# Three query parts in the second attention layer, and another order in the last stage

### What is the reference?

```python
x = x + L0_xattn(layernorm(x), ctx)             # cross attention with biases
x = x + L0_ffn(layernorm(x))                    # two of eight experts per token
x = x + L1_xattn(layernorm(x), ctx, mask)       # 16 heads of 16, masked
x = x + L1_ffn(layernorm(x))

def L1_ffn(x):                                  # w1: 1024 x 256, w2: 256 x 1024
    h = act_quant(x) @ weight_quant(w1).T       # per token to 8 bits; ternary weights
    h = depthwise_conv1d(h, conv_w, conv_b)     # three taps along the tokens
    h = silu(h)
    return act_quant(h) @ weight_quant(w2).T
```

### What was edited?

In the second attention layer the query parts are batches 0 to 1, 2 to 4 and 5 to 7 instead of two halves (the statistics before were made for batches 0 to 2, 3 and 4 to 7). The first part is padded with zeros to 256 columns. The weight transposes `fw` 3 and 4 stand behind the first transposes of x, and 5 to 7 in steps 1 and 2; the values of batch 1 move from step -1 to step 0; batches 2 to 7 are combined in steps -1, 0, 1, 3, 8 and 10. GpSimd gathers two batches before the statistics of the first part instead of four. In the last stage GpSimd normalizes and quantizes batch 7 in place of VectorE, `lower` moves to step 5, `hr` has four buffers in place of two, the second diagonal stands earlier in ScalarE's order, the first half's four second products have places of their own in two banks, all eight additions stand at the end, and the output goes in three stores.

```diff
-                    order += [("fw", q) for q in range(3, 8)] + queries0
-                    order += [("k", 1, 0), ("k", 1, 1), ("v", 1, 0), ("v", 1, 1)]
+                    order += queries0[:2] + [("fw", 3), ("fw", 4)] + queries0[2:]
...
-                parts = (0, 4, B) if first else (0, 3, 4, B)
+                parts = (0, 4, B) if first else (0, 2, 5, B)
+                combined_at = {} if first else {-1: 2, 0: 3, 1: 4, 3: 5, 8: 6, 10: 7}
+                moments_at = {0: 1} if first else {2: 1, 12: 2}
+                normal_at = {1: 1} if first else {3: 1, 14: 2}
+                turned_at = {2: 1} if first else {4: 1, 15: 2}
+                queries_at = {3: (1, 0), 4: (1, 1)} if first else {5: (1, 0), 6: (1, 1), 16: (2, 0), 18: (2, 1)}
...
-                            for b in range(4):
+                            for b in range(2):
                                 gather(b)
                             load_turned(1)
+                            g_.memset(xnt[:, :, :, 2 * S:256].bitcast(F32), 0.0).then_inc(padded, 1)
...
                         deviation(0)
                         if not first:
-                            deviation(1)
-                            for b in range(4, B):
+                            for b in range(2, B):
                                 gather(b)
+                                if b == 3:
+                                    load_turned(2)
...
                             combined(1)
-                            combined(2)
                             moments(0)
-                            combined(3)
-                            moments(1)
                             normal(0)
-                            normal(1)
                             turned_x(0, 0)
                             turned_x(0, 1)
...
+                            w = max(width(n), 256)
+                            product(bank("q", n, m)[:, 0:w], [(wr[:, 0, 0, k, ms], wr[:, 1, 0, k, ms]) for k in range(DC)],
+                                    [(xnt[:, 0, k, 0:w], xnt[:, 1, k, 0:w]) for k in range(DC)]).then_inc(is_filled("q", n, m), 1)
...
-                hr = sb("bf_hr", [128, 2, HALF], I32)
+                hr = sb("bf_hr", [128, 4, HALF], I32)
...
-                pd = [[pt[:, 0:512], pt[:, 512:1024]] * 2, [pu[0], pu[1], pu[2], pa[0]]]
+                pd = [[pt[:, at:at + D] for at in (0, 512, D, 512 + D)], [pu[0], pu[1], pu[2], pa[0]]]
...
+                        for lo, hi in ((0, HB), (HB, HB + 2), (HB + 2, B)):
+                            sp.wait_ge(d_out, hi)
+                            sp.dma_start(out.rearrange("b s d -> s b d")[:, lo:hi], x_sb[:, lo:hi]).then_inc(stored, 16)
...
+                        pool.wait_ge(rstd_out, 1)
+                        g.tensor_scalar(xn[:, B - 1], x_sb[:, B - 1], mv[:, 0:1], rstd[:, 0:1], ALU.subtract, ALU.mult)\
+                            .then_inc(xn_out, 1)
+                        pool.wait_ge(xq_out, 1)
+                        g.tensor_scalar(xr[:, B - 1], xn[:, B - 1], rs[:, 0, B - 1:B], NR, ALU.mult, ALU.add).then_inc(xr_out, 1)
+                        pool.wait_ge(xr_out, 1)
+                        g.tensor_scalar(xr[:, B - 1], xr[:, B - 1], NR, dq[:, 0, B - 1:B], ALU.subtract, ALU.mult).then_inc(xh_out, 1)
...
-                        for j in range(2, 5):
-                            rounded(0, j)
+                        rounded(0, 2)
                         diagonal(1)
-                        for j in range(5, FC):
+                        for j in range(3, FC):
                             rounded(0, j)
...
                             taps(0, j)
-                            if j == 0:
-                                normal()
                             if j == 1:
-                                quantized()
+                                last_scales()
                             if j >= 2:
                                 highest(0, j - 2)
-                        lower()
+                            if j == 5:
+                                lower()
...
                             rounded(1, j)
-                            if j in (3, 5):
-                                add(j - 3)
-                                add(j - 2)
-                        for b in batches(1):
+                        for b in range(B):
                             add(b)
...
-                        down(0)
-                        pe.wait_ge(m_out, 2 * FC)
-                        for j in range(3):
-                            down_last(j)
-                        down(1)
-                        for j in range(3, FC):
+                        down()
+                        for j in range(FC):
                             down_last(j)
```

More of the change, by code:

```diff
@@ L289, in attention_layer, with part_of, part_columns, width @@
                     order = [("wt", 1), ("wt", 0), ("wt", 2), ("wt", 3)] + [("fw", q) for q in range(3)] + keys0 + values0
[L290 to L291 removed]
+                    order += queries0[:2] + [("fw", 3), ("fw", 4)] + queries0[2:]
                 late = 0 if first else 4
                 ahead = 1 if first else 2
[L294 removed]
+                parts = (0, 4, B) if first else (0, 2, 5, B)
[4 more added lines that the diff above has]
+                queries_at = {3: (1, 0), 4: (1, 1)} if first else {5: (1, 0), 6: (1, 1), 16: (2, 0), 18: (2, 1)}
+                def part_of(b):
+                    return [lo <= b < hi for lo, hi in zip(parts, parts[1:])].index(True)
+                def part_columns(n):
+                    return slice(parts[n] * S, parts[n + 1] * S)
+                def width(n):
+                    return (parts[n + 1] - parts[n]) * S
                 for t in range(-1, NQ + 4):
@@ L301, in attention_layer @@
                     order += step + [u for u in work if 0 <= u[1] < B and (u[0] not in "kv" or u[1] >= ahead)]
-                    order += {2: [("xt", 1, 0), ("xt", 1, 1)], 3: [("q", 1, 0)], 4: [("q", 1, 1)]}.get(t - late, [])
+                    if t in turned_at:
+                        order += [("xt", turned_at[t], 0), ("xt", turned_at[t], 1)]
+                    if t in queries_at:
+                        order += [("q", *queries_at[t])]
+                    if not first:
+                        order += {-1: [("k", 1, 0), ("k", 1, 1)], 0: [("v", 1, 0), ("v", 1, 1)],
+                                  1: [("fw", 5), ("fw", 6)], 2: [("fw", 7)]}.get(t, [])
                     if first:
@@ L488, in _ @@
                         if not first:
-                            deviation(1)
-                            for b in range(4, B):
+                            for b in range(2, B):
                                 gather(b)
+                                if b == 3:
+                                    load_turned(2)
                         for t in range(-1, NQ + 4):
                             b, g = divmod(t, 4)
-                            if t == late:
-                                deviation(len(parts) - 2)
-                            if g == 0 and 0 <= b and b + 2 < B and not first:
+                            if t in moments_at:
+                                deviation(moments_at[t])
+                            if g == 0 and 0 < b and b + 2 < B and not first:
                                 load_turned(b + 2)
@@ L578, in values, with normal @@
                             a.activation(dst, src, ACT.Copy).then_inc(is_read("v", b, n), 1)
[L580 to L591, removed]
+                        def normal(n, c):
+                            wait_filled(act, "xt", n, c)
+                            if n:
+                                wait_filled(act, "q", n - 1, 1)
+                            a.activation(xnt[:, 0, c, 0:width(n)], bank("xt", n, c)[:, 0:width(n)], ACT.Copy).then_inc(xt_hi, 1)
@@ L592, in queries @@
+                        def queries(n, m):
+                            wait_filled(act, "q", n, m)
+                            src = bank("q", n, m)[:, 0:width(n)]
+                            dst = qp[:, 0, m, 0:width(n)]
+                            if n:
+                                act.wait_ge(qz_even, 2 * (DC * (n - 1) + m) + 2)
+                                act.wait_ge(qz_odd, 2 * (DC * (n - 1) + m) + 2)
                             if mask is None:
-                                a.activation(qp[:, 0, m], src, ACT.Identity, bias=b_col[:, m:m + 1]).then_inc(q_hi, 1)
+                                a.activation(dst, src, ACT.Identity, bias=b_col[:, m:m + 1]).then_inc(q_hi, 1)
@@ L594, in queries, with odd_heads @@
                             else:
-                                a.activation(qp[:, 0, m], src, ACT.Copy).then_inc(q_hi, 1)
-                        def odd_heads(half, m):
+                                a.activation(dst, src, ACT.Copy).then_inc(q_hi, 1)
+                        def odd_heads(n, m):
                             act.wait_ge(side_out, 1)
-                            cols = slice(half * HALF, (half + 1) * HALF)
```

(126 more changed lines are left out.)

21 lines of the change are left out of this document (9 added, 12 removed).

### What does the profiler show before the change?

How to read it: one execution, slowest core, us unless ns; L and a number is a source line. 1 busy time by engine, 2 the same in 40 slices (tenths; PEclk the granted TensorE clock), 3 DMA queues, 4 the chain that set the end, 5 groups by cost and what they waited for, 6 DMA issues and landing times. The chain is left out here.

```text
span 638.7 us, 14771 instructions
## 1 busy us (share of the span) xinstructions
PE 541.2 (85%) x5314; PEld 462.8 (72%) x5314; DVE 365.8 (57%) x1132; ACT 364.1 (57%) x863; POOL 176.2 (28%) x271
## 2 busy tenths in 40 slices
PE   2898999999884269999999997679999999858646
PEld 2777878888673169899999997567878888636435
DVE  3776676676754701132222115599787778847885
ACT  2778888778754023222333224488887887836463
POOL 2132453434315141111111004702354334340000
PEclk9999999999998569999999997799999999997868
DMA  6472101112002997756555504311110110000002
GB/s 162 141 204 74 55 29 67 51 49 78 3 2 70 361 324 258 242 178 222 196 182 180 189 24 108 114 53 49 51 49 9 46 50 3 2 2 1 0 1 58
DMA packets 33514, 62.80 MB, mean 98 GB/s; under 512 B 4146, under 2 KB 24451, under 8 KB 33316
## 3 DMA queue, kind: packets, MB, share of 16 engines
q1 hardware_dynamic: 29700, 47.97, 22.9%
q0 software_dynamic: 2928, 10.75, 5.8%
q10 hardware_dynamic: 816, 3.15, 1.3%
HBM read 51.11 MB, written 10.75 MB: 97 GB/s over the span
## 5 line engine op out<-in xcount | busy, mean ns | idle before, releaser
L1562 ACT ACTIVATE ex_h_t<-ex_h,b_e 128x128 f32<-128x128 f32 x168 | 47.9, 368 | 125.5 <-PE ex_h L1746 125.5
L1153 PEld LDWEIGHTS a_ring<-ident,w_all 112*125 112x125 f32 x768 | 88.7, 188 | 24.1 <-issue 12.6
L1153 PE MATMUL a_ring<-ident,w_all 112*125 112x112 f32 x768 | 100.1, 280 | 6.9 <-ACT w_all L613 6.6
L621 ACT ACTIVATE w_all<-a_ring 125x448 f32<-125x448 f32 x128 | 62.7, 541 | 44.7 <-PE a_ring L1153 44.7
L1746 PE MATMUL ex_h<-ex_xg_t,w_s 128*128 128x128 f32 x672 | 80.1, 278 | 0.5 <-issue 0.5
L1746 PEld LDWEIGHTS ex_h<-ex_xg_t,w_s 128*128 128x128 f32 x672 | 78.5, 195 | 0.7 <-issue 0.7
L856 DVE TENSOR_REDUCE a_mx<-a_s 112x2 f32<-112x750 f32 x64 | 59.6, 931 | 28.9 <-PE a_s L1144 28.9
L1765 PE MATMUL ex_y<-w_all,ex_h_t 128*128 x336 | 75.9, 379 | 0.0
L863 DVE CUSTOM_DVE_ANT_0 w_all<-a_s,mask_sb 112x375 f32<-112x375 f32 x128 | 65.5, 545 | 16.8 <-PE a_ring L36 10.9
L613 ACT ACTIVATE w_all<-w_all,a_shift 112x375 f32<-112x375 f32 x128 | 69.7, 601 | 7.1 <-DVE a_shift L868 5.4
L1668 DVE TENSOR_TENSOR ex_y_sb<-ex_y,b_all 128x256 f32<-128x256 f32 x21 | 8.9, 424 | 104.8 <-PE ex_y L1765 104.7
(11 more groups left out here) (297 smaller groups left out, 816.3 us busy)
## 6 DMA issues: line engine op xcount, KB each, us to landing
w_s<-in_L_ffn_W SPq DMA_DIRECT2D x18, 1024.0 KB, 5.7
w_all<-in_L_ffn_W SPq DMA_DIRECT2D x8, 1024.0 KB, 11.7
ct_dram<-a_ct SPq DMA_DIRECT2D x8, 752.0 KB, 4.4
a_ct<-ct_dram POOLq DMA_DIRECT2D x8, 752.0 KB
w_s<-in_L_ffn_W ACTq DMA_DIRECT2D x3, 1024.0 KB, 11.3
w_all<-in_ctx SPq DMA_DIRECT2D x8, 375.0 KB
y_slots<-ex_y_sb SPq DMA_DIRECT2D x21, 128.0 KB, 1.7
w_ud<-in_L_ffn_w SPq DMA_DIRECT2D x2, 1024.0 KB, 9.3
```

The costliest lines, as they stand in the source:

```text
L621: a.activation(et[:, t % 2, kc], bank("et", t, kc)[0:KP, 0:4 * S], ACT.Copy)\
L1153: last = nc.tensor.transpose(bank("et", t, kc)[0:KP, r * S:(r + 1) * S], es[:, t % 2, r, kc * KP:(kc + 1) * KP], ident[0:S, 0:S])
L1562: last = a.activation(h_t[:, i % 2, f], hb[i % 2][:, f * 128:(f + 1) * 128], ACT.Gelu, bias=b1_e[:, i % 2, f:f + 1])
```

### What were the times without the change?

| | us |
|---|---|
| median of three runs | 641.34 (641.27 to 641.98) |
| profiled execution | 640.71 |
| span of its profile | 638.7 |
| TensorE, share of the span busy | 541.2 (85%) |
| VectorE | 365.8 (57%) |
| ScalarE | 364.1 (57%) |
| GpSimd | 176.2 (28%) |
| second attention layer, first weight transposes | at 388.33 |
| last stage, first products | at 575.84 |

### What did the forecast say?

TensorE was taken to wait in the layer's head and to limit the later steps, VectorE to pace the last stage; 3.5 us from the layer plus 4.7 from the last stage made 8.2, so 633.1 us, range 629.5 to 637.5.

### Did it help?

Change in run time: -0.61%.

The changed kernel takes 638.64 us, the median of six runs (636.53 to 640.17); the kernel before took 641.31 us in the six runs beside it (640.14 to 642.74). The ratio on record, which is not the quotient of the two medians, is 0.9939 with a 95% interval from 0.9915 to 0.9963, so the kernel is faster by 0.4 to 0.9%; the medians alone differ by 2.67 us, 0.4%. The forecast was 633.1 us, and the measured time lies above its range.

What follows compares the result with a forecast made beforehand.

Steps and rivals of the forecast that it cites:

- 4.7 in the last stage: Last stage, where VectorE sets the pace: gains of 2.7, 0.3, 1.2 and 0.5 us, together 4.7 us.
- The layer's earlier start: Head of the second attention layer: a smaller first part brings the first scores near 406.5, some 6 us earlier.
- I keep 3.5 us of the 6: Second layer: of the head's 6 us, 3.5 us stay, as work moved into the loop is only partly free.
- The rival named for a slower kernel: Loop's extra VectorE and ScalarE pieces outweigh the head's gain, GpSimd's hops hold up the tail: about 643 us, chance 0.04.
- VectorE's wait between the halves of the last stage, 2.7 us: Last stage: VectorE's bubble from 595.95 to 598.65 closes with the lower part of xh made at step 5: 2.7 us.
- 0.3 us for its relief by GpSimd: Last stage: batch 7's three wide operations on GpSimd free about 1 us of VectorE; hops delay transposes, so 0.3 us.
- The second diagonal and the roundings, 1.2 us: Last stage: diagonal ahead of two roundings, and four buffers, end roundings and last products some 1.2 us earlier.
- The smaller last store: End of the last stage: the last store, 4.3 us from last add to span's end, halves in size: 0.5 us.

### Why was the prediction wrong?

The forecast was 8.2 us, 3.5 in the second layer and 4.7 in the last stage. The measured gain is 2.7 us by the medians and 3.9 by the ratio on record, and the main cause is that only the last stage gives anything. With the last stage alone changed the kernel took 638.1 us, a ratio of 0.9935, as much as the full change (0.9939). With the layer alone changed it took 642.8 us, a ratio of 1.0019 with an interval from 0.9997 to 1.0041.

**The layer's earlier start: right, with part of the number the clock's.** The first scores were forecast some 6 us earlier; they come 5.1 us earlier within the layer (19.0 us after its first transposes, 24.1 before). Over all pairs of traces it is 4.3 to 6.7 us, with TensorE's granted clock between 0.50 and 1.00 at the end of this stretch. A smaller first part does shorten the path through gathering, statistics, transposes and products.

**"I keep 3.5 us of the 6": this step failed.** It left 2.5 us for all the work that moves into the loop. The forecast allowed for TensorE becoming the limit in the later steps, yet gave the moved work no price of its own from those steps. The kernel before had TensorE busy 54.44 of 55.05 us in steps 12 to 23, so there was no room for a third set of transposes and products. With the third part left out, the scores of the last three batches reading other batches' queries, these steps are 4.45 us shorter, 55.50 in place of 59.95 us, and the kernel took 634.5 us. Of the 4.45 us, 2.77 are TensorE's own work and 1.68 are waits that come with it, among them scores that wait for VectorE's maxima behind the third part's splits. The second part, with 336 columns, saved nothing against the half of 448 that it replaced: steps 4 to 11 take 42.32 us, before 42.27, though TensorE is busy 0.47 us less. The three weight transposes moved into steps 1 and 2 take 1.09 + 0.65 = 1.74 us of TensorE there, and steps 0 to 3 grow by 1.85 us, while TensorE's idle time in them falls only from 2.63 to 2.33 us. No run has these transposes by themselves, and other pairs of traces have a growth of 0.6 to 1.9 us, so what they cost is not shown. In sum, without the layer's end, -5.08 + 1.85 + 0.05 + 4.90 - 0.34 = +1.38 us.

**A loss that was not forecast: the clock at the layer's end.** Another 1.55 us go where nothing was changed. Behind an idle gap of 1.79 us at the last step, TensorE falls from 2.4 to 1.2 GHz in the new layer (granted clock 0.50 from 566 to 569 us) and not in the old: 24 products take 1.35 us in place of 0.78. With ten idle transposes put into the gap the clock stays and the stretch takes 18.4 us again, not 20.0. In that run the last stage took 1.4 us longer, at a lower clock, so a gain of the whole kernel from the filling is not shown.

**The rival named for a slower kernel was half right.** It had extra pieces of VectorE and ScalarE delay the scores by more than the head gains. The scores were delayed by more than that, but mostly by TensorE's own third part and the waits around it; without it only 0.45 us of the 4.90 in steps 12 to 23 remain. With the layer alone changed the kernel is slower by a few tenths of a per cent at most, and the last stage outweighs that.

**VectorE's wait between the halves of the last stage, 2.7 us, and 0.3 us for its relief by GpSimd: too high, the second with the wrong sign.** The wait ahead of the second half's first taps, before and after, with the wait that is new in the fifth of the first half's eight chunks; the last line is from a run of the full change with the normalizing and quantizing of batch 7 back on VectorE:

```profile
598.65 0.68 DVE L1949 SCALAR_TENSOR_TENSOR bf_conv<-bf_u,cw,bf_conv 128x444 f32<-128x444 f32 x1 [2.71 <-ACT bf_conv L1871]
```

```profile
590.97 0.68 DVE L1978 SCALAR_TENSOR_TENSOR bf_conv<-bf_u,cw,bf_conv 128x444 f32<-128x444 f32 x1 [0.88 <-ACT bf_conv L1909]
...
600.32 0.68 DVE L1978 SCALAR_TENSOR_TENSOR bf_conv<-bf_u,cw,bf_conv 128x444 f32<-128x444 f32 x1 [0.66 <-ACT bf_conv L1909]
```

```profile
599.18 0.68 DVE L1976 SCALAR_TENSOR_TENSOR bf_conv<-bf_u,cw,bf_conv 128x444 f32<-128x444 f32 x1 [0.66 <-ACT bf_conv L1901]
```

The wait does not close: 0.66 of the 2.71 us stay, as the taps still wait for the middle tap, which ScalarE makes from the first product. With batch 7 on VectorE the first taps of the second half come 2.04 us earlier in the stage than before, and with batch 7 on GpSimd 1.88. GpSimd frees VectorE of 1.10 us, but its hand-offs delay batch 7's transposes, and the products and taps of the fifth chunk behind them wait 0.88 us; in all the move costs 0.16 us. From there to the end of the second half's scales per token 0.46 us are lost again: VectorE waits 1.01 us, 0.32 before, for products of TensorE at a granted clock of 0.50, and two other traces of the new stage in which the clock held have no such wait. So up to these scales the stage gains 1.42 us (43.61 to 42.19 us from its first products), not 3.0.

**The second diagonal and the roundings, 1.2 us: too low.** The diagonal, the matrix that carries the second half's scales to TensorE, starts 0.02 us after them in place of 1.67, which is worth 1.65 us. From there to the last addition the trace has 0.18 us less, but this stretch takes 13.1 to 14.2 us over five traces of the new stage, so no gain is shown there. The smaller last store was put at 0.5 us and gives 0.6: from the last addition to the end of the span 3.69 us in place of 4.29. So the stage gains 1.42 + 1.65 + 0.18 + 0.60 = 3.85 us of the 4.7.

### What carries over to other kernels?

A shorter first piece starts a pipeline earlier, but what is cut off must still be done: price each later piece by the windows of the steps that it lands in, and if the engine that limits them is busy 99% of the time, count all of its work, and the waits that it brings (here 1.68 us on 2.77). Read busy and idle time of the stages where the moved work arrives, not only of the stage that it leaves. An operation moved to a freer engine helps only if no engine on the path waits for the hand-off: here 1.10 us of relief turned into a loss of 0.16.

### What was not expected of the hardware?

TensorE's clock fell after the same 1.79 us of idleness in four traces of the new layer and held in three of the old. The granted clock from 566 to 571 us was 0.69 after and 1.00 before; filling the gap with transposes kept it at 1.00 from 564 to 570 us. The Trainium skill, in "TensorE: Matmul & The Clock Gate", What's actually happening, says that recent activity of the array sets the clock, and that the moment of a change depends on where in a free-running window the work lands. That the filled gap kept the clock agrees with the first; whether the second explains the difference between the two layers, no run here shows.

GpSimd's operations on 112 x 256 elements differ widely. Its timeline in the last stage after the change:

```profile
581.18 1.24 POOL L1887 TENSOR_SCALAR xn<-x_sb,bf_mv,bf_rstd 112x256 f32<-112x256 f32 x1
586.16 0.47 POOL L1890 TENSOR_SCALAR w_ud<-xn,bf_rs 112x256 f32<-112x256 f32 x1 [3.73 <-DVE bf_rs L1963]
586.73 1.14 POOL L1892 TENSOR_SCALAR w_ud<-w_ud,bf_dq 112x256 f32<-112x256 f32 x1
```

VectorE took 0.40, 0.35 and 0.35 us for the same three. The two that begin with a subtraction took about three times as long on GpSimd, the one that multiplies and adds 1.3 times; seven earlier operations of each form in the kernel before took 1.25, 0.47 and 1.15 us on GpSimd in the mean. Why the forms differ is not shown. The Trainium skill, in "GPSIMD Engine Reference", section 3.1, Elementwise, counts about 2.6 cycles per element on GpSimd against about one on VectorE, measured on an addition of two tensors. The trace before has such an addition on 112 x 256 elements, 0.73 us on GpSimd (mean of eight) and 0.42 on VectorE (mean of 16): GpSimd is slower there too, 1.7 times in time, and the two slow forms above go well beyond that.
